# A two-layer network with local attention and experts on eight cores: the unit orders of all four engines, the fillers and the PSUM banks changed

## The chip, the cores and the metric

The kernel runs on the 8 cores of one Trainium2 chip. Each core computes one sequence of the batch of 8, and the cores do not speak to each other. The metric is the device time of the slowest core in microseconds (us). A core has five engines with a queue of instructions each: TensorE (PE, with its weight loads as PEld), VectorE (DVE), ScalarE (ACT), GpSimd (POOL) and SyncE (SP), which here only issues DMAs. Each works its queue in the written order, and they wait for each other by semaphores.

## The reference

For each of 8 sequences of 512 tokens with 128 channels:

```
x = x + hyena(layernorm(x))           # projection to 3 x 128, then two gated
                                      # causal convolutions, 256 taps, by FFT
y = layernorm(x)
for l in 0, 1:                        # local transformer, 8 heads of 64
    q, k, v = shift(y) @ wqkv[l]
    q, k = xpos(l2norm(q) * qs, l2norm(k) * ks)
    y = y + attention(q, k, v, windows of 64 and the one before) @ wo[l]
    h = layernorm(shift(y)) * g + b
    a, g = split(h @ w1[l] + b1)
    y = y + (a * gelu(g)) @ w2[l] + b2
x = x + y
x = x + attn1(layernorm(x))           # softmax row sums times v
x = x + experts(layernorm(x))         # 8 experts, top 2, hidden 256, relu
```

## The kernel before

A sequence is four tiles of 128 tokens, in two pairs. The work is written as about 640 units, such as `qkv(l, t, n)` for layer l, tile t and n = 1 (k), 0 (q), 2 (v). A unit has a part on each engine that it needs, and a table, `PROGRAM`, gives for each of TensorE, ScalarE, VectorE and GpSimd the order in which its parts stand. Only the name is in the table: the n-th `qkv` is the n-th key in a fixed list. Names with digits in this text are name and keys: qkv011 is layer 0, tile 1, k.

For TensorE each name also carries a digit for each of the PSUM banks it writes (8 banks). `take` makes the unit wait until the last user of that bank has been read, so a bank may add a wait, and the queue stands behind it.

The order of the work, with its lines in the profile:

- hyena: hyT (transposes of y, L531 and L533), hyV (projection, L543 and L546), spec (spectra of the filters, L569), cvA (forward transform, L581), cvB (inverse, L589 to L595), hyG (the gates, L557 and L560), hyO (L600). VectorE multiplies between cvA and cvB, and combines in cvC (behind cvB) and cvI (ahead of the second cvA); xadd adds to x. Then lnA and lnB, a layernorm over VectorE and GpSimd, and xT, a transpose (L610).
- layer: qkv (three matmuls, L491, L492 and L494; the third waits for the low part of the transposed input, hT_lo), ScalarE's square sq, VectorE's sum ssq and rope, ScalarE's rn (three small operations), GpSimd's rsum and kr, the transposes qkt (L626) and their copies on ScalarE, sim (scores, L633 and L648), mx on VectorE, ex (four exponentials) on ScalarE, pt (transposes and copies), av, nrm, ot, wo (L687). Then the shift and layernorm, sh (L695 to L699) and fl, the transpose fT (L706), w1 (gelu, its table is loaded by L813) and w2 (L724) with its sum on VectorE. xT of the next layer needs w2 of its pair.
- the end: zT, l1p, sc and av1 (the simple attention), gate, gT, gb, and exA and exB, two matmul groups for each of 16 pairs of a token pair and an expert (L792 is exB). VectorE adds each exB to x, and SyncE stores.
- `split`, on ScalarE and GpSimd, cuts weights in a high and a low part; nothing waits for one but the first use of its weight.
- `warm`, 72 units of TensorE on a tile of zeros (L521, two matmuls each): they compute nothing, and keep TensorE running.

Of the kernel before, what the change touches and what calls it, by code (L numbers as in the profile page):

```python
# [154 lines left out]

PROGRAM = {
    "tensor": """
        warm.0 warm.1 warm.2 warm.3 warm.4 warm.5 warm.6 warm.7 warm.0 warm.1 warm.2 hyT.34 warm.5 warm.6 warm.7 warm.0
        hyV.12 spec.3 cvA.5 hyG.6 cvB.01 hyG.2 warm.3 warm.5 spec.0 warm.7 cvA.3 warm.5 cvB.40 warm.5 warm.3 warm.1
        warm.4 warm.5 warm.3 warm.1 warm.4 warm.5 hyO.3 warm.0 warm.7 warm.1 warm.4 warm.5 warm.2 warm.6 warm.0 warm.7  # L160
        warm.1 warm.4 warm.5 xT.2 warm.6 qkv.3 qkv.0 xT.7 qkv.1 qkv.4 qkv.5 qkv.6 qkv.2 qkv.3 qkv.1 qkt.7 warm.6 qkv.0
        qkt.6 sim.74 qkv.5 qkv.6 qkt.1 qkt.2 pt.7 pt.3 sim.14 av.27 qkt.0 qkt.3 warm.2 pt.1 sim.20 pt.3 warm.5 warm.4
        ot.7 av.51 qkt.4 wo.3 qkt.7 ot.5 sim.21 wo.4 pt.3 sh.6 pt.7 warm.5 pt.0 warm.4 warm.2 warm.5 pt.1 av.43 fT.2
        av.57 ot.0 w1.1 w1.6 w1.4 ot.3 wo.2 wo.5 sh.0 w2.7 warm.1 xT.6 warm.3 warm.2 warm.5 warm.4 fT.1 qkv.7 qkv.3
        w1.2 w1.5 w1.0 qkv.4 qkv.6 w2.1 qkv.7 xT.2 qkt.5 qkv.0 qkv.3 qkv.1 qkt.6 qkv.4 qkt.2 qkv.0 sim.75 qkt.3 qkv.6
        sim.12 qkv.3 qkt.7 qkt.0 pt.5 pt.1 sim.76 pt.0 pt.2 av.51 av.02 ot.5 warm.1 pt.7 ot.0 wo.1 qkt.2 wo.5 qkt.0
        sh.1 sim.34 pt.2 warm.5 warm.0 av.67 fT.5 pt.0 pt.2 ot.3 w1.1 w1.6 w1.4 av.75 warm.0 w2.2 ot.1 wo.6 wo.3 warm.4
        warm.0 warm.7 zT.5 sh.2 l1p.16 sc.40 warm.3 fT.7 warm.5 warm.1 warm.6 warm.3 warm.2 warm.5 warm.1 warm.6 warm.3
        warm.2 w1.0 w1.4 w1.5 zT.1 w2.6 exA.3 exA.2 exA.7 exA.0 gate.4 zT.5 exB.1 l1p.63 exA.2 sc.70 exB.5 gT.4 exA.6
        gb.2 exB.4 exA.2 exB.3 exB.0 exA.7 exB.1 exB.6 zT.2 exB.5 gate.4 exA.3 exA.7 exA.0 exB.2 exA.1 exA.6 exA.5 gT.4  # L170
        exB.3 exA.7 gb.0 exB.1 exB.6 exA.4 exB.5 exB.0 exB.2 exB.3
    """,
    "scalar": """
        hyT sd spec cvB split masks split split spec split split cvB split split split split split split xT sq sq xT rn
        vc sq vc sq rn rn qkt sq rn qkt sq vc rn sq ex ex qkt qkt pt pt rn sq ex qkt qkt ex rn pt pt rn ot ex qkt vc
        qkt ot split ex ex ex pt pt pt pt split fT split ot w1 w1 ot w1 xT fT sq sq w1 w1 w1 rn sq rn sq xT vc vc rn
        qkt sq sq rn qkt qkt rn rn sq qkt ex sq ex ex qkt qkt ex pt pt pt pt ex rn ot rn ot vc vc qkt split qkt ex pt
        pt ex ex fT pt w1 pt w1 w1 ot ot zT l1p sc fT w1 w1 w1 zT exA exA exA exA zT l1p gate exA gT sc exA exA exA zT
        exA exA exA gate exA exA gT exA exA exA
    """,  # L180
    "vector": """
        lnA lnA lnB lnB bf sd cvB cvC cvI cvB cvC xadd lnA xadd lnB lnA xT lnB ssq rope xT ssq rope ssq rope ssq rope
        ssq rope mx mx rope ssq rope mx ssq nrm mx rope ssq nrm mx mx nrm nrm wo mx wo mx sh fl nrm nrm fT nrm nrm w1
        w1 wo wo w1 sh w2 fl xT fT rope w1 ssq w1 w1 ssq rope w2 rope ssq xT ssq rope rope ssq ssq rope mx mx rope mx
        rope mx ssq ssq mx nrm nrm nrm nrm mx wo wo sh mx mx fl nrm nrm fT w1 w1 w1 nrm add2 nrm w2 lnA wo lnB wo zT sh
        l1p fl sc av1 fT lnA w1 lnB w1 w1 add2 zT w2 lnA lnB zT gate sc gb l1p exB av1 exB lnA exB exB lnB exB zT exB
        exB exB gate gb exB exB exB exB exB exB exB exB
    """,
    "gpsimd": """
        lnA lnA split split split rope0 split split split lnA lnA rsum kr rsum kr rsum rsum kr kr rsum rsum kr kr split  # L190
        rsum rsum kr kr split split split split split sh split split fl sh fl rsum kr rsum rsum kr kr rsum kr rsum rsum
        kr kr rsum rsum kr kr sh fl split lnA sh fl lnA lnA lnA
    """,
}

# [1229 lines left out]
```

How the kernel before makes its waits and increments, by code:

```python
        @block.sync  # L451
        def _(sp):
            sp.dma_start(x[:, of_pair(0), :], x_rows[:, of_pair(0), :]).then_inc(x_in[0], 16)
            for name in packs:
                if name not in BESIDE:
                    sp.dma_start(pack_sb[name], pack_dram[name]).then_inc(loaded[name], 16)
            sp.wait_ge(setup_vec, 1)
            for l, t in TILES:
                sp.wait_ge(sem["v_sb"], n_of("v_sb", (l, t)))
                if l:
                    sp.wait_ge(sem["av_ps"], n_of("av_ps", (l - 1, min(t + 1, T - 1))))
                sp.dma_start(vskew[0:WIN, t], vv[0:WIN, t]).then_inc(v_moved[t], 16)
                if t < T - 1:
                    sp.dma_start(vskew[WIN:P, t + 1], vv[WIN:P, t]).then_inc(v_moved[t + 1], 16)
            for p in range(PAIRS):
                sp.wait_ge(sem["ex_x"], n_of("ex_x", (p, E - 1)))
                sp.dma_start(out_rows[:, of_pair(p), :], x[:, of_pair(p), :]).then_inc(out_done, 16)
            sp.wait_ge(out_done, 16 * PAIRS)
# [1 line left out]
        @block.tensor  # L472
# [4 lines left out]
            def need(name):  # L477
                if name not in seen:
                    seen.add(name)
                    pe.wait_ge(loaded[name], LOADED)
# [1 line left out]
            def need_split(name):  # L483
                if name not in seen:
                    seen.add(name)
                    pe.wait_ge(sem["w_lo"], n_of("w_lo", (name, len(pieces(name)) - 1)))
# [28 lines left out]
                if stage == "warm":  # L516
                    pe.wait_ge(setup_row, 1)
                    o = take(stage, key, "F")
```

## Time and profile before

| | |
|---|---|
| runs, us | 175.39, 177.46, 189.53; median 177.46 |
| span of the profiled execution | 172.7 on the page; cores 171.9 to 172.9 |
| TensorE busy | 160.7 us, 93% |
| VectorE, ScalarE, GpSimd | 120.7 (70%), 111.5 (65%), 69.5 us (40%) |
| chain that ended last | TensorE 59%, VectorE 13%, DMA 10%, ScalarE 9% |
| DMA | 11.38 MB, almost all before 34 us |

A span is shorter than a run's time by what lies around it. The busy time of TensorE is that of pipelined matmuls, so 93% is a queue that is nearly always occupied and not an array at its peak. Of this time the fillers (L521) hold 24.7 us.

### The profile page before, as it was taken

The page shows a single profiled execution, that of the slowest core. Times are in us where ns is not written, and L with a number is a line of the kernel's source. Part 1 is how long each engine was busy: PE and PEld are TensorE (multiplying, and loading weights), DVE is VectorE, ACT ScalarE, POOL GpSimd, SP SyncE. Part 2 cuts the span into 40 slices and gives each one's busy share as a digit, 9 for nine tenths or more (in the row PEclk, how much of TensorE's full clock was granted, in tenths as well). Part 3 has the DMA queues.
Part 4 walks back from the last instruction along what each step waited for, and adds up shares of the span by engine and source line. Part 5 has one row for each costly group of instructions (what it writes and reads, how often), then busy time and mean ns, then how long its engine had stood idle before and what let it go on. Part 6 is the DMA issues. An engine that isn't in the chain of part 4 may idle for free.

```text
span 172.7 us, 4332 instructions; the slowest of 8 cores (171.9 to 172.9 us)
## 1 busy us (share of the span) xinstructions
PE 160.7 (93%) x1532; PEld 141.3 (82%) x1532; DVE 120.7 (70%) x408; ACT 111.5 (65%) x291; POOL 69.5 (40%) x76
## 2 busy tenths in 40 slices
PE   6999988798899999989989999999998899999993
PEld 6988888576668989978947779878977798999992
DVE  4623939789989647557999966465586747988273
ACT  2120266178999999906899999896248377725630
POOL 0300199318998993831399944240131010010000
PEclk9999999999999999999999999999999999999999
DMA  6899999305020010000014000400000000001000
GB/s 137 216 301 316 313 337 325 147 0 123 21 46 0 4 31 4 4 4 0 0 25 104 0 0 4 96 0 4 2 0 0 6 0 0 0 4 32 0 0 30
DMA packets 3814, 11.38 MB, mean 66 GB/s; under 512 B 465, under 2 KB 1746, under 8 KB 3410
## 3 DMA queue, kind: packets, MB, share of 16 engines
q1 hardware_dynamic: 3376, 10.79, 21.8%
q10 hardware_dynamic: 418, 0.33, 0.8%
q8 instruction: 12, 0.20, 0.5%
...
HBM read 8.99 MB, written 0.26 MB: 54 GB/s over the span
## 4 chain that ended last, share of the span: by engine, by line
PE 59%; DVE 13%; DMA 10%; ACT 9%; issue 3%; POOL 2%; SPq 1%; DVEq 0%; ACTq 0%
DMA pack_attn<-in_attn 10%; PE ps L792 9%; PE ps L687 4%; PE ps L672 4%; PE ps L648 4%; PE ps L501 4%; PE ps L498 4%; PE ps L658 4%; PE ps L499 4%; PE ps L626 3%; PE ps L724 3%; ACT spectra L913 3%; PE ps L633 2%; PE ps L494 2%; PE ps L680 2%
## 5 line engine op out<-in xcount | busy, mean ns | idle before, releaser
L521 PE MATMUL ps<-still 128*128 128x256 f32 x144 | 24.7, 316 | 1.5 <-DVE qT L1007 1.5
L521 PEld LDWEIGHTS ps<-still 128*128 128x128 f32 x144 | 20.7, 212 | 1.6 <-DVE qT L1007 1.5
L1365 POOL TENSOR_TENSOR rs<-rs,neg_half 128x2 f32<-128x2 f32 x8 | 5.5, 694 | 35.2 <-DVE rs L1014 35.1
L991 ACT ACTIVATE pack_experts<-ps,pack_experts 128x256 f32<-128x256 f32 x32 | 12.6, 475 | 8.9 <-PE ps L501 6.7
L913 ACT ACTIVATE spectra<-ps,peak 128x128 f32<-128x128 f32 x64 | 18.2, 399 | 0.2
L792 PE MATMUL ps<-pack_experts 128*128 128x128 f32 x128 | 16.1, 276 | 0.0
L792 PEld LDWEIGHTS ps<-pack_experts 128*128 128x128 f32 x128 | 15.2, 192 | 0.7 <-issue 0.5
L1403 POOL TENSOR_TENSOR t<-t,ss 128x512 f32<-128x512 f32 x12 | 12.4, 1040 | 5.9 <-ACT ss L878 5.7
L1360 POOL TENSOR_TENSOR wqkv_lo<-pack_attn,wqkv_hi 128x512 fp32r<-128x512 f32 x6 | 7.6, 1275 | 15.1 <-ACT wqkv_hi L826 15.1
L1180 DVE TENSOR_REDUCE peak<-ps 128x4 f32<-128x512 f32 x16 | 10.6, 683 | 4.0 <-PE ps L648 4.0
L1146 DVE TENSOR_REDUCE ss<-sq 128x8 f32<-128x512 f32 x16 | 10.7, 677 | 0.7 <-ACT sq L863 0.6
L491 PE MATMUL ps<-wqkv_hi,hT_hi 128*128 128x512 f32 x24 | 10.5, 437 | 0.6 <-ACT hT_hi L850 0.6
L1332 DVE SCALAR_TENSOR_TENSOR x<-ps,lg,x 128x128 f32<-128x128 f32 x32 | 9.7, 345 | 1.9 <-PE ps L792 1.2
L813 ACT ACT_TABLE_LOAD x7 | 9.0, 1283 | 2.5 <-issue 2.4
L863 ACT ACTIVATE sq<-ps 128x512 f32<-128x512 f32 x16 | 9.5, 598 | 1.7 <-PE ps L494 1.5
L494 PE MATMUL ps<-wqkv_hi,hT_lo 128*128 128x512 f32 x24 | 9.8, 409 | 0.4 <-DVE hT_lo L1014 0.3
L1397 POOL TENSOR_TENSOR t<-t 128x512 f32<-128x512 f32 x8 | 10.2, 1280 | 0.0
L658 PE MATMUL ps<-pack_permute,spectra 128*128 128x128 f32 x64 | 9.7, 277 | 0.3 <-ACT spectra L913 0.2
L498 PE MATMUL ps<-zT_hi,e_w_hi 128*128 128x256 f32 x32 | 9.7, 304 | 0.0
L648 PEld LDWEIGHTS ps<-arena,qT 64*64 64x64 f32 x256 | 6.9, 133 | 3.2 <-ACT qT L901 2.5
L492 PE MATMUL ps<-wqkv_lo,hT_hi 128*128 128x512 f32 x24 | 9.5, 395 | 0.0
L923 ACT COPY pT<-ps 128x512 f32<-128x512 f32 x16 | 9.0, 635 | 0.6 <-PE ps L658 0.6
...
## 6 DMA issues: line engine op xcount, KB each, us to landing
...
```

What stands on the lines that cost most here:

```text
L491: mm(o, acts[0], weights[0], start=True, stop=False)
L494: return mm(o, acts[1], weights[0], start=False, stop=True)
L498: mm(o, weights[0], acts[0], start=True, stop=False)
L521: last = mm(o[:, 0:CP], still[:, 0:P], still[:, 0:CP], start=True, stop=True)
L648: last = mm(o[par][q, j * FRAME:j * FRAME + n_keys], qT[ring(stage, key)][d, j, q], keys, start=False, stop=j == HEADS // 2 - 1)
L658: last = tr(o[:, j * P:(j + 1) * P], src[:, par, j, :], ident)
L792: last = mm(o[:, n * D:(n + 1) * D], eh[ring("exA", key, 4)][:, c, n * P:(n + 1) * P], w["e_w2"][:, e, c, :], start=c == 0, stop=c == EH / ...
L913: last = activation(pr[g][:, par, j, :], o[:, j * FRAME:(j + 1) * FRAME], ACT.Exp, bias=peak[:, g, par, j:j + 1])
L991: activation(eh[ring("exA", key, 4)][:, c, :], bank(stage, key, "h")[:, c * CP:(c + 1) * CP], ACT.Relu, bias=w["e_b1"][:, e, c:c + 1]).the ...
L1146: v.reduce_sum(ss[:, g4, 0, of_heads], sq[:, of_heads, :], AX).then_inc(sem["ss"], 1)
L1180: v.tensor_reduce(peak[:, g, par, :], bank("sim", (l, t), par).rearrange("p (j k) -> p j k", k=FRAME), AX, ALU.max, negate=True).then_inc( ...
L1403: g_.tensor_tensor(t1[g4][:, n, :, :], t1[g4][:, n, :, :], ss[:, g4, 2, of_heads].unsqueeze(2).to_broadcast([P, HEADS, DH]), ALU.mult).the ...
```

## The change

All four orders in `PROGRAM` are written anew, and the banks with them. Each engine does the same units with the same instructions, and there are 72 fillers before and after. The core of the difference:

```
     "tensor": """
-        warm.0 warm.1 warm.2 warm.3 warm.4 warm.5 warm.6 warm.7 warm.0 warm.1 warm.2 hyT.34 warm.5 warm.6 warm.7 warm.0
...
+        warm.0 warm.1 warm.2 warm.3 warm.4 warm.5 warm.6 warm.7 warm.0 warm.1 warm.2 warm.5 hyT.72 hyG.7 hyV.60
...
```

Fillers by place (units): before hyT 11, now 12; between hyT and hyV 4, now none; around the convolutions 4, now 7; before hyO 9, now 6; before xT00 12, now 9; from there to the end of the kernel 32, now 38, of which the last 4 stand behind the last unit.

*TensorE, from the start to the first inverse transform.* The rows are L521 filler, L531 and L533 hyT, L543 and L546 hyV, L569 spec, L581 cvA, L557 and L560 hyG, L589 cvB (one line more in the changed kernel). Before:

```order
L533 MATMUL ps<-pack_permute,y 128x128
L521 MATMUL ps<-still 128x256 x8
L543 MATMUL ps<-qT 128x128
L546 MATMUL ps<-pack_mix,arena 128x128 x4
L569 MATMUL ps<-pack_filters 128x128 x8
L581 MATMUL ps<-arena,pack_dft 128x128 x4
L557 MATMUL ps<-qT 128x256 x2
L560 MATMUL ps<-pack_mix,arena 128x256 x2
L589 MATMUL ps<-arena,pack_dft 128x128 x4
```

Now:

```order
L534 MATMUL ps<-pack_permute,y 128x128
L558 MATMUL ps<-qT 128x256 x2
L561 MATMUL ps<-pack_mix,arena 128x256 x2
L544 MATMUL ps<-qT 128x128
L547 MATMUL ps<-pack_mix,arena 128x128 x4
L570 MATMUL ps<-pack_filters 128x128 x8
L582 MATMUL ps<-arena,pack_dft 128x128 x4
L522 MATMUL ps<-still 128x256 x6
L590 MATMUL ps<-arena,pack_dft 128x128 x4
```

hyG0 went from between cvA0 and cvB0 to directly behind hyT, where four fillers stood, and three fillers stand behind cvA0. Further on spec1 moved ahead of two fillers that stood on either side of it.

*TensorE, from the last wo of layer 0 to the first qkv of layer 1.* L687 is wo, L695 to L699 sh01, L724 w2 of pair 0, L610 xT10, L706 fT01. Before:

```order
L687 MATMUL ps<-pack_attn,oT 128x128 x4
L695 MATMUL ps<-y,pack_attn 128x128
L698 MATMUL ps<-edge,pack_attn 128x64
L699 MATMUL ps<-y,pack_attn 128x64
L724 MATMUL ps<-pack_ffn,pack_attn 128x128 x6
L521 MATMUL ps<-still 128x256 x2
L610 MATMUL ps<-pack_permute,y 128x128 x2
L521 MATMUL ps<-still 128x256 x8
L706 MATMUL ps<-pack_permute,fl 128x128 x2
```

Now:

```order
L688 MATMUL ps<-pack_attn,oT 128x128 x4
L725 MATMUL ps<-pack_ffn,pack_attn 128x128 x6
L696 MATMUL ps<-y,pack_attn 128x128
L699 MATMUL ps<-edge,pack_attn 128x64
L700 MATMUL ps<-y,pack_attn 128x64
L611 MATMUL ps<-pack_permute,y 128x128 x2
L522 MATMUL ps<-still 128x256 x6
```

w200 went ahead of sh01, a filler between w200 and xT10 is gone, and fT01 now comes behind two qkv units.

*ScalarE, the first feed-forward block.* L939 is fT00, L826 a weight split, L931 the copy of ot, L950 the gelu of w1. Before:

```order
L939 ACTIVATE hn_hi<-ps,pack_ffn 128x256
L939 ACTIVATE ps<-ps,pack_ffn 128x256
L826 CAST e_w_hi<-pack_experts 128x512
L931 COPY pack_filters<-ps 128x512
L813 ACT_TABLE_LOAD
L950 ACTIVATE pack_ffn<-ps,pack_ffn 128x256 x2
```

Now:

```order
L940 ACTIVATE hn_hi<-ps,pack_ffn 128x256
L940 ACTIVATE ps<-ps,pack_ffn 128x256
L814 ACT_TABLE_LOAD
L951 ACTIVATE pack_ffn<-ps,pack_ffn 128x256
L932 COPY pack_filters<-ps 128x512
L951 ACTIVATE pack_ffn<-ps,pack_ffn 128x256
```

The split is further back, and the table is loaded directly behind fT00. Other changes that the prediction speaks of: on ScalarE ex011 comes ahead of pt010 and the copies of qkt021 and qkt020 (before: behind the two qkt copies), ex110 and ex111 come behind pt100, qkt121, vc13, qkt120 and pt101, the square of tile 1 of layer 1 and vc10 come ahead of the second table load, and the last weight split comes behind ot12. In layer 1 TensorE takes av10 ahead of pt110 and pt111, and av11 behind ot10. On GpSimd the rope table is made ahead of the first weight splits, and later splits stand in layer 1 and not in layer 0.

## Rows read from the trace of the kernel before

**Rows 1.** The page's busy times, and core 0 in the list of cores
```profile
PE 160.7 (93%) x1532; PEld 141.3 (82%) x1532; DVE 120.7 (70%) x408; ACT 111.5 (65%) x291; POOL 69.5 (40%) x76
...
core 0: 172.9 us, clock 1.000
```

**Rows 2.** Stretches: length, busy us of PE, PEld, DVE, ACT, POOL; clock, DMA, GB/s
```profile
34.30:66.00 31.70, 30.08 (x337) 24.18 (x338) 25.97 (x64) 28.79 (x86) 24.93 (x24) 1.00 0.14 31
...
85.30:111.60 26.30, 25.82 (x318) 20.47 (x316) 21.11 (x54) 25.58 (x77) 17.41 (x17) 1.00 0.16 37
...
137.20:170.00 32.80, 32.80 (x270) 31.28 (x269) 22.58 (x101) 17.83 (x46) 1.38 (x2) 1.00 0.02 5
```

**Rows 3.** Timeline, TensorE: start, length, operation, count, [idle before and who ended it]
```profile
12.96 1.16 PE L581 MATMUL ps<-arena,pack_dft 128*128 128x128 f32 x8
14.05 1.13 PE L557 MATMUL ps<-qT 1*128 1x256 f32 x4
15.11 1.13 PE L560 MATMUL ps<-pack_mix,arena 128*128 128x256 f32 x4
16.07 1.05 PE L589 MATMUL ps<-arena,pack_dft 128*128 128x128 f32 x8
```

**Rows 4.** Timeline, VectorE: the products of cvB0, the end of cvI1
```profile
14.16 1.35 DVE L1014 TENSOR_TENSOR arena<-ps,spectra 128x512 f32<-128x512 f32 x3 [3.50 <-PE ps L581]
...
21.46 1.07 DVE L1014 TENSOR_TENSOR arena<-ps,arena 128x128 f32<-128x128 f32 x3
```

**Rows 5.** Timeline, TensorE: fillers behind hyT, and spec0
```profile
7.49 1.20 PE L521 MATMUL ps<-still 128*128 128x256 f32 x8
...
10.81 2.05 PE L569 MATMUL ps<-pack_filters 128*128 128x128 f32 x16 [0.62 <-DMA pack_filters<-in_filters]
```

**Rows 6.** Chain that ended last, 14 to 23 us: start, length, what
```profile
22.61 0.24 PE ps L521 x2
```

**Rows 7.** Timeline, TensorE: fillers, hyO, fillers, xT00
```profile
26.56 2.39 PE L521 MATMUL ps<-still 128*128 128x256 f32 x18
29.51 0.71 PE L600 MATMUL ps<-arena,pack_permute 128*128 128x128 f32 x4 [0.56 <-DVE arena L1014]
29.98 3.11 PE L521 MATMUL ps<-still 128*128 128x256 f32 x24
33.02 0.44 PE L610 MATMUL ps<-pack_permute,y 128*128 128x128 f32 x2
```

**Rows 8.** Timeline, GpSimd: the last weight split before layer 0
```profile
27.49 1.33 POOL L1360 TENSOR_TENSOR wqkv_lo<-pack_attn,wqkv_hi 128x512 fp32r<-128x512 f32 x1
```

**Rows 9.** Timeline, ScalarE: the four exponentials of ex011
```profile
54.72 1.19 ACT L913 ACTIVATE spectra<-ps,peak 128x128 f32<-128x128 f32 x4
```

**Rows 10.** Timeline, ScalarE: split, gelu table, w1002
```profile
69.66 0.62 ACT L826 CAST e_w_hi<-pack_experts 128x512 fp32r<-128x512 f32 x1
...
71.02 1.28 ACT L813 ACT_TABLE_LOAD   x1
...
73.51 0.48 ACT L950 ACTIVATE pack_ffn<-ps,pack_ffn 85x256 f32<-85x256 f32 x1
```

**Rows 11.** Timeline, TensorE: w200 and xT10
```profile
75.94 1.56 PE L724 MATMUL ps<-pack_ffn,pack_attn 128*128 128x128 f32 x12
...
78.02 0.44 PE L610 MATMUL ps<-pack_permute,y 128*128 128x128 f32 x2 [0.28 <-DVE y L1014]
```

**Rows 12.** Timeline, ScalarE: the table load behind w1012
```profile
84.06 1.28 ACT L813 ACT_TABLE_LOAD   x1
```

**Rows 13.** Timeline, ScalarE: vc12 and vc13, and the last split
```profile
107.46 1.08 ACT L885 COPY arena<-ps 128x512 f32<-128x512 f32 x2
...
108.89 0.65 ACT L826 CAST e_w_hi<-pack_experts 128x512 fp32r<-128x512 f32 x1
```

**Rows 14.** Timeline, TensorE: the first 11 fillers
```profile
1.46 4.92 PE L521 MATMUL ps<-still 128*128 128x256 f32 x22 [1.46 <-DVE qT L1007]
```

More of the change, by code:

```diff
@@ L157 @@
     "tensor": """
[L158 to L171, printed above, removed]
+        warm.0 warm.1 warm.2 warm.3 warm.4 warm.5 warm.6 warm.7 warm.0 warm.1 warm.2 warm.5 hyT.72 hyG.7 hyV.60
@@ new lines @@
+        spec.3 cvA.5 warm.1 warm.4 warm.1 cvB.32 hyG.0 spec.1 warm.6 warm.5 cvA.6 warm.2 warm.2 cvB.31 warm.2
+        warm.2 warm.4 warm.3 warm.2 warm.2 hyO.4 warm.7 warm.6 warm.2 warm.3 warm.0 warm.1 warm.7 warm.4 warm.1
+        xT.0 warm.5 warm.5 qkv.7 warm.4 qkv.2 warm.0 xT.1 qkv.4 qkv.0 warm.6 warm.3 warm.7 qkv.3 qkv.4 qkt.7
+        qkv.6 qkv.5 qkv.2 qkt.0 warm.1 sim.74 qkt.1 qkv.2 warm.0 warm.3 warm.6 qkt.1 qkv.0 pt.6 pt.1 sim.54
+        av.13 qkt.6 qkv.7 pt.2 qkt.1 ot.3 pt.5 sim.40 av.26 qkt.5 wo.2 qkt.1 ot.4 sim.53 wo.1 pt.0 sh.1 pt.5
@@ new lines @@
+        warm.6 pt.2 warm.0 pt.7 av.43 fT.1 av.25 ot.0 w1.6 w1.3 ot.5 w1.2 wo.1 wo.7 w2.5 sh.2 xT.7 warm.1 warm.1
+        warm.3 qkv.0 qkv.7 fT.4 qkv.2 qkv.5 w1.1 w1.4 w1.0 warm.2 warm.7 qkv.1 warm.2 w2.0 warm.3 xT.4 qkv.6
+        qkt.0 qkt.3 qkv.5 qkv.7 qkv.6 qkv.2 qkt.3 sim.51 qkt.4 qkv.3 sim.07 qkt.5 pt.6 qkv.4 qkt.3 pt.6 sim.15
+        av.23 pt.6 pt.4 ot.7 warm.3 av.30 qkt.2 pt.7 ot.3 wo.1 wo.4 qkt.1 pt.2 sh.4 sim.30 warm.5 warm.5 av.61
+        fT.2 warm.4 pt.3 pt.7 ot.4 w1.1 w1.2 w1.6 av.10 w2.5 ot.0 wo.7 warm.2 wo.2 zT.1 sh.0 l1p.67 sc.45 fT.6
@@ L172 @@
+        warm.0 warm.2 warm.2 warm.2 warm.5 warm.5 w1.5 w1.6 w1.0 warm.2 zT.1 warm.2 warm.4 w2.2 exA.1 exA.7
+        exA.4 gate.3 exA.5 zT.1 exA.0 l1p.75 exB.2 exB.1 sc.67 gT.0 exA.3 gb.4 exA.0 exB.5 exB.4 exB.6 exA.3
+        exB.7 exB.5 zT.0 exB.4 exA.3 exA.2 gate.6 exA.0 exA.6 exA.2 exA.5 exB.7 exB.3 gT.0 exB.1 gb.0 exA.6
+        exA.5 exB.2 exB.6 exB.0 exB.4 exB.6 warm.3 warm.7 warm.1 warm.2
     """,
     "scalar": """
-        hyT sd spec cvB split masks split split spec split split cvB split split split split split split xT sq sq xT rn
@@ L175 @@
[L175 to L179, printed above, removed]
+        hyT sd spec cvB split spec split cvB split split split split split masks split split xT split sq sq xT
@@ new lines @@
+        vc rn rn sq sq split vc sq qkt rn qkt vc rn sq qkt ex ex qkt sq rn pt pt rn sq ex ex pt qkt qkt rn pt ot
+        rn ex qkt qkt vc ot ex ex pt ex pt pt split pt fT w1 ot w1 ot w1 split xT sq fT sq vc split w1 sq w1 w1
+        rn rn sq xT rn qkt vc sq qkt rn sq vc qkt rn rn qkt sq ex sq ex pt qkt vc qkt pt ex ex rn pt pt ex ot rn
+        qkt ot ex pt qkt pt ex ex fT w1 pt pt w1 w1 ot split ot zT l1p sc fT w1 w1 w1 zT exA exA exA zT exA l1p
+        gate exA gT exA sc exA exA zT exA exA exA exA gate gT exA exA exA exA
@@ L180 @@
     """,
     "vector": """
[L182 to L185, printed above, removed]
@@ L186 @@
-        l1p fl sc av1 fT lnA w1 lnB w1 w1 add2 zT w2 lnA lnB zT gate sc gb l1p exB av1 exB lnA exB exB lnB exB zT exB
-        exB exB gate gb exB exB exB exB exB exB exB exB
+        lnA lnA lnB lnB bf sd cvB cvC cvI cvB cvC xadd lnA xadd lnB lnA xT lnB rope ssq ssq rope xT ssq rope
+        rope ssq rope mx mx rope ssq ssq rope ssq mx mx nrm nrm rope ssq mx nrm mx nrm mx wo wo mx sh fl nrm nrm
+        fT nrm nrm w1 w1 w1 wo wo w2 sh xT fl rope fT ssq rope w1 w1 w1 ssq rope w2 ssq ssq xT rope rope ssq ssq
@@ L188 @@
+        rope mx mx rope rope mx mx ssq mx nrm nrm ssq mx nrm nrm wo wo sh mx mx fl nrm nrm fT add2 w1 w1 w1 nrm
+        nrm w2 lnA wo lnB wo zT sh fl sc l1p add2 av1 fT lnA w1 lnB w1 w1 zT w2 lnA lnB zT gate sc l1p gb exB
+        av1 lnA exB exB lnB exB exB zT exB exB gate exB gb exB exB exB exB exB exB exB exB
     """,
     "gpsimd": """
-        lnA lnA split split split rope0 split split split lnA lnA rsum kr rsum kr rsum rsum kr kr rsum rsum kr kr split
-        rsum rsum kr kr split split split split split sh split split fl sh fl rsum kr rsum rsum kr kr rsum kr rsum rsum
@@ L192 @@
-        kr kr rsum rsum kr kr sh fl split lnA sh fl lnA lnA lnA
+        lnA lnA rope0 split split split lnA lnA split rsum kr rsum kr rsum kr rsum kr rsum kr rsum kr rsum split
+        rsum kr kr split sh fl split split sh fl split rsum rsum kr kr rsum kr rsum kr rsum split kr rsum kr
+        rsum split kr split rsum kr split sh fl split split lnA sh fl lnA lnA lnA
     """,
```

## Prediction

> **What bounds the kernel now.** I read the page's busy times first, then the stretches by engine, then each engine's timeline, unit by unit. Times here are of core 0, the slowest, whose span is 172.9 us [rows 1]. TensorE has matmuls under way for 93% of the page's span, no other engine for more than 70%. The stretches say the same thing with a change of second: from 34.3 us, where the first qkv unit starts, to 66 and again from 85.3 to 111.6 ScalarE is busy 28.8 of 31.7 and 25.6 of 26.3 us beside a full TensorE, and from 137.2 to 170.0 TensorE alone is full, 32.8 of 32.8 [rows 2]. So the end is set by TensorE's queue, which runs strictly in written order, and in the two attention stretches by ScalarE's as well. The fillers (warm) are in that queue too: a filler is 0.26 us (3.11 us for 12 units [rows 7]), and where the real unit behind it is not ready it costs nothing. I look for three things: real work that another unit blocks, a wait that moves, and fillers that stand before a unit that is ready.
>
> **The first stretch, up to the first qkv unit.** The table for cvA0 arrives by DMA, cvA0 starts at 12.96, and VectorE makes its first product from 14.16 to about 14.85 (one third of three operations with 1.35 us, the first being the longest). cvB0 needs that product, but TensorE is then in hyG0, which takes 14.05 to 16.07, 1.13 and 1.13 us, so cvB0 starts at 16.07 [rows 3, 4]. After the change hyG0 stands directly behind hyT, where now four fillers run from 7.49 and TensorE later idles 0.62 us for the filter table, until 10.81 [rows 5]. Its 2.1 us at 7.4 to 9.6 push hyV (about 1.2 us) to about 10.9 and spec0 by at most 0.2 us; spec0's 16 matmuls in 2.05 us then end before cvA0's table is there, so this edit costs nothing at cvA0. Behind cvA0 come three fillers, 0.72 us, which end at about 14.6, before the product is ready. cvB0 therefore starts at about 14.9 rather than 16.2 (in issue time): **1.3 us**.
>
> What follows keeps it. cvB0, VectorE's cvC0 and cvI1 are a chain; hyG1 behind cvB0 ends at about 19.1, before cvC0 wants its second half. Now cvA1 also stands behind two fillers, spec1 and one more filler, the last with 0.24 us up to 22.85 [rows 6], while VectorE was ready at 22.53 [rows 4]. With spec1 ahead of two fillers they end at about 21.3, and VectorE is ready at 21.2: another **0.1 us**. From cvA1 to the first qkv unit the chain is VectorE's: 0.56 us idle before hyO at 29.51, then 12 fillers that end just when xT00 may start at 33.02 [rows 7]. Afterwards 6 fillers stand before hyO and 9 behind it, so TensorE idles about 1.3 us before hyO and some 0.4 us behind it, at no cost in time. GpSimd does the rope table ahead of the three weight splits, and its last piece of this stretch now starts at 27.49 [rows 8]; earlier weights are not waited for, the first qkv unit comes 5 us later. This term is 1.4 us, between 0.9 (GpSimd or a late row of weights takes some back) and 1.6.
>
> **Layer 0 attention.** The same units with the same durations, and 9 fillers in place of 6 up to pt010 (2 and 2 around the first qkv units, 3 in qkv01, 1 and 3 around sim00). ScalarE pairs its copies differently: the square of qkv011 comes after two rn units, and ex011 (four exponentials, 1.19 us) comes before the copies of qkt021 and qkt020, for which sim02 waits [rows 9]. Followed unit by unit with the durations of before, sim00 ends 0.9 us earlier against the first qkv unit, sim02 1.0 us later, and ex020 stands within 0.2 us of where it is, since two rn units and ot00 lie before it on ScalarE in either order. One weight split less stands ahead of ex021, so that sim03 is 0.4 and fT00 about 0.8 us early.
>
> **The layer boundary.** ScalarE now does a split (0.62), the ot02 copy and only then the load of the gelu table (1.28), and w1002 starts at 73.51 [rows 10]. Afterwards the table is loaded straight behind fT00; with fT00 0.9 us early, w1002 ends near 72.6, 1.4 us earlier. TensorE takes w200 before sh01 instead of behind it: now sh01 ends and w200 runs 75.94 to 77.50, and xT10 starts at 78.02 [rows 11]. Afterwards w200 can run from about 73.8 and xT10 at about 75.9: **2.1 us** at this place, with sh01 only 0.2 us earlier, as 0.75 us of its 0.95 go to w200.
>
> **Layer 1.** How much of the 2.1 us lives? The FFN of pair 1 hangs on sh01, so ScalarE's next table load, now at 84.06 [rows 12], moves by only 0.45 us. From there ScalarE has no gap until pt121, in either order. It has three pieces less in that stretch: the square of tile 1 and the copy vc10 are done earlier, and the last split (0.65) is done later [rows 13]. A copy is 0.54 (two in 1.08 [rows 13]), so 1.7 us less, and 2.1 us would be the gain if ScalarE alone decided. But ex110 stands behind five copies afterwards, about 1.2 us later, pt111 ends where it ends now, and av11, wo10, wo11, sh10 and sim13 follow on TensorE; sim13 ends about 0.5 us early. Then the gelu table again comes directly after fT10, and the two pt copies after the first w1 unit: w1100 is 1.3, w1102 0.7 and w210 0.9 us early. From there to exA00 the order hardly moves; the six fillers (before: ten) end before w1110 is ready, so they cost nothing in either order. I take 1.0 us for the whole of layer 0 to layer 1, between 0.3 and 2.1.
>
> **The tail.** The same 16 exA, 16 exB and small units without a filler among them; TensorE was full for 32.8 us [rows 2] and has the same to do. exB07 waits perhaps 0.2 us for VectorE. The four fillers behind exB17 lie beside VectorE's last 0.6 us and the store. Zero, between 0 and +0.5.
>
> **Sum.** 172.9 - 1.4 - 1.0 = 170.5 us of span. The lowest run shown, 175.39, is 2.5 us more than the span, which I take as what lies around it, so the profiled execution would be 173.0. The median shown, 177.46, is 2.1 us above the lowest; with a third run at 189.53 the level of an ordinary run is uncertain, and I take the mean of the two low ones, 176.4, less 2.4: **174.0 us**. Its own range, from the bounds of the two terms, is 172.5 to 175.5.
>
> **Two rules weighed.** *Idle time and the clock.* The trace grants core 0 its full clock throughout [rows 1], and only the fillers at the start show the other level: 22 matmuls in 4.92 us against 24 in 3.11 us later [rows 7, 14], 1.2 against 2.4 GHz. The Trainium skill, TensorE: Matmul & The Clock Gate, section on the clock gate, says that activity releases the throttle and idleness brings the low level back. By that rule fewer fillers before hyO speak against the change. *The shared port.* xadd0 reads two SBUF tensors, and afterwards starts near 28.1, while GpSimd's last split of the stretch, 1.33 us long [rows 8], ends at about 27.3. The Trainium skill, SBUF, section on its two sides, says that such a VectorE operation and a GpSimd one exclude each other for a whole instruction. By that rule a split that comes 1 us later than I work out takes up to 1.3 of the 1.4 us back. The trace of before has GpSimd idle at that place, so no row here tests it.
>
> **Rivals.** *The boundary gain lives whole* (15%). For it: ScalarE is the fuller queue in layer 1 and loses 1.7 us of work. Against it: ex110 is put behind five copies. 172.9 - 1.4 - 2.1 = 169.4 of span, 172.9 us. *The attention orders eat the boundary gain* (25%): exponentials before the copies that sim02 waits for, and the late ex110, cost 1.2 us each, if TensorE's queue passes them on rather than hiding them, which my unit walk has hidden in part. Then the sum is -1.4 + 0.2 to -1.4 + 1.4: 175.2 to 176.4 us, no change. *The clock falls* (7%): TensorE stands idle 1.3 us before hyO, not 0.56. A unit then costs about 1.7 to 2 times as much [rows 7, 14]. To be 2% slower the 2.4 us and 3.5 more must be lost, which is 6 us, so some 12 us of full queue at the low level; one spell of 4 us costs 2 us and ends at no change. Price of the case that decides: 180 us. Against it: idle gaps of 0.6 us [rows 5, 7] cost nothing so far. *Nothing arrives* (8%): a later DMA than that of core 0 hides the first term, 175 to 177. The forecast itself has 45%.
>
> **Chances.** Two per cent is 3.5 us, about what a measurement of this kernel can tell from no change. Faster by over 2%: the first rival and the low side of the forecast, 26%. Slower by over 2%: the clock and a block in a queue that I have missed, 9%. Within: 65%. The range takes in both neighbours of the forecast, 171.3 to 177.3 us.
>
> **What would show it.** Right: TensorE's cvB0 within 2 us of cvA0's start; first qkv unit near 32.9 us; w200 before sh01 with xT10 3.5 us earlier than at 78.02; ScalarE's table load near 82.2; sim13 about 2 us earlier than now; exB units in an unbroken row at the end. Wrong: a granted clock under 1 after 27 us; filters or the rope table later than TensorE wants them; a TensorE wait of over 1 us ahead of sim02, av11 or exB07; a busy GpSimd beside xadd0.

## The result, and the profile after

| | before | after |
|---|---|---|
| runs, us | 175.39, 177.46, 189.18, 189.53; median 183.32 | 176.94, 178.86, 179.54, 180.78; median 179.2 |
| ratio after / before | | 1.018, 95% interval 1.011 to 1.025 |
| predicted | | 174.0 (171.3 to 177.3) |

The changed kernel is 1.1 to 2.5% slower, so that it is slower is clear, and whether by more than 2% is not. The prediction had it 2% faster. In some executions, whatever the kernel, two or more cores run at a mean clock of 0.82 to 0.93; the ratios leave such executions out, and the counts and means of cores below leave out such cores.

The page of the changed kernel, its first row, its engines, its clock by slices of 4.5 us and its chain (before: TensorE 160.7 us, [rows 1]):

```profile
span 179.0 us, 4332 instructions; the slowest of 8 cores (172.5 to 179.0 us)
...
PE 167.4 (94%) x1532; PEld 145.0 (81%) x1532; DVE 120.5 (67%) x408; ACT 111.3 (62%) x291; POOL 69.9 (39%) x76
...
PEclk9955899999999999999999999999999999999999
...
PE 57%; ACT 23%; issue 7%; DVE 5%; DMA 4%; POOL 2%; ACTq 0%; POOLq 0%; DVEq 0%
```

TensorE does the same 1532 matmuls in 6.7 us more, and the clock row has a 5, 5, 8 where it should have nines. The list of cores tells the two effects apart:

```profile
core 0: 173.2 us, clock 1.000
core 1: 177.0 us, clock 0.981
core 2: 172.6 us, clock 1.000
core 3: 175.0 us, clock 0.990
core 4: 179.0 us, clock 0.971
```

Cores 0 and 2 are within 0.3 us of before's 172.9. Cores 1, 3 and 4 are 2 to 6 us longer, each with a mean clock below 1. A run's time is that of its slowest core, and in all four runs at least one core had a mean clock of 0.97 to 0.99.

**The core that lost its clock.** Core 4, by stretches (length, busy us of PE, PEld, DVE, ACT, POOL; clock, DMA, GB/s), and TensorE's timeline there:

```profile
5.60:9.00 3.40, 1.53 (x13) 1.29 (x11) 2.19 (x7) 0.74 (x2) 0.24 (x1) 1.00 1.02 291
9.00:19.20 10.20, 10.07 (x35) 8.18 (x36) 0.42 (x1) 0.37 (x1) 1.11 (x1) 0.50 0.98 326
```

```profile
9.13 2.07 PE L558 MATMUL ps<-qT 1*128 1x256 f32 x4 [1.99 <-DMA pack_mix<-in_mix]
...
15.72 3.62 PE L570 MATMUL ps<-pack_filters 128*128 128x128 f32 x16
19.13 1.10 PE L582 MATMUL ps<-arena,pack_dft 128*128 128x128 f32 x8
```

hyG0 stands directly behind hyT and waits 1.99 us for the DMA of its weights. From 9.0 us the granted clock is 0.50, which is 1.2 GHz, up to 19.2 us: spec0's 16 matmuls take 3.62 us where they took 2.05 [rows 5]. The first qkv unit then starts at 39.3 us, 5.9 later than the 33.4 that is the mean of the five cores at full clock. The trace records 6.8 us of half clock in core 1 (first qkv unit 3.9 us late) and 3.4 us in core 3 (1.9 us late).

**The core at full clock.** Core 0, TensorE, against [rows 3, 5]:

```profile
6.74 0.41 PE L534 MATMUL ps<-pack_permute,y 128*128 128x128 f32 x1
...
8.12 1.10 PE L558 MATMUL ps<-qT 1*128 1x256 f32 x4 [0.33 <-ACT arena L830]
...
11.62 1.95 PE L570 MATMUL ps<-pack_filters 128*128 128x128 f32 x16
13.40 1.06 PE L582 MATMUL ps<-arena,pack_dft 128*128 128x128 f32 x8
14.21 1.10 PE L522 MATMUL ps<-still 128*128 128x256 f32 x6
15.24 1.16 PE L590 MATMUL ps<-arena,pack_dft 128*128 128x128 f32 x8
...
28.77 0.71 PE L601 MATMUL ps<-arena,pack_permute 128*128 128x128 f32 x4 [0.50 <-DVE arena L1015]
```

cvB0 follows cvA0 after 1.84 us, not 3.11, as predicted; but cvA0 itself is 0.44 us late. The first qkv unit starts at 33.55 (before 34.29), 0.74 us early. ScalarE and TensorE at the layer boundary, against [rows 10, 12] and [rows 11]:

```profile
69.00 1.28 ACT L814 ACT_TABLE_LOAD   x1
...
72.23 0.47 ACT L951 ACTIVATE pack_ffn<-ps,pack_ffn 85x256 f32<-85x256 f32 x1
...
83.94 1.28 ACT L814 ACT_TABLE_LOAD   x1
```

```profile
73.82 1.50 PE L725 MATMUL ps<-pack_ffn,pack_attn 128*128 128x128 f32 x12
...
75.84 0.44 PE L611 MATMUL ps<-pack_permute,y 128*128 128x128 f32 x2
```

xT10 is 2.2 us early and the second table load only 0.1. Two stretches of core 0, against [rows 2]:

```profile
85.30:111.60 26.30, 25.11 (x318) 20.68 (x317) 19.88 (x51) 24.57 (x74) 19.81 (x20) 1.00 0.12 28
137.20:170.00 32.80, 32.80 (x269) 31.07 (x268) 22.86 (x101) 17.87 (x46) 1.38 (x2) 1.00 0.02 6
```

ScalarE idles 1.7 of the 26.3 us of layer 1's stretch, not 0.7, and nearly all of it at the stretch's end. It copies pt121 at 110.01 (before: 112.25) and then waits 2.05 us for the maximum of sim13:

```profile
110.01 0.59 ACT L924 COPY pT<-ps 128x512 f32<-128x512 f32 x1
112.65 1.67 ACT L914 ACTIVATE spectra<-ps,peak 128x128 f32<-128x128 f32 x6 [2.05 <-DVE peak L1181]
```

So that places can be compared whatever the start was, the next table has the end of each unit on TensorE, us behind the start of the first qkv unit, worked out from the timelines of one core at full clock for each kernel (before and changed: core 0). The cores of these two kernels at full clock agree within 0.15.

```
                 sim00  sim02  sim03  fT00   sh01   xT10   xT11   sim13  w210   exA00   exB17
before           12.04  22.12  28.56  34.41  41.81  44.16  52.94  77.33  87.27  103.84  135.73
changed          11.28  23.46  28.62  34.40  42.39  42.73  53.57  78.32  87.86  104.40  136.72
difference       -0.76  +1.34  +0.06  -0.01  +0.58  -1.43  +0.63  +0.99  +0.59   +0.56   +0.99
```

So a core at full clock gains 0.74 at the start and loses 0.99 behind it, which is the 0.3 us between 172.9 and 173.2. The rest of the loss is the clock.

### The profile page after: what moved, and what is told of

Same layout as the page of the kernel before. It is cut to its first block, busy times and chain, and to the rows that moved or that the text cites. A ratio compares the mean times of both kernels' runs of the same rounds, so it can differ in the third digit from the quotient of the medians.

```text
span 179.0 us, 4332 instructions; the slowest of 8 cores (172.5 to 179.0 us)
## 1 busy us (share of the span) xinstructions
PE 167.4 (94%) x1532; PEld 145.0 (81%) x1532; DVE 120.5 (67%) x408; ACT 111.3 (62%) x291; POOL 69.9 (39%) x76
## 4 chain that ended last, share of the span: by engine, by line
PE 57%; ACT 23%; issue 7%; DVE 5%; DMA 4%; POOL 2%; ACTq 0%; POOLq 0%; DVEq 0%
PE ps L793 8%; ACT spectra L914 6%; DMA pack_mix<-in_mix 4%; PE ps L522 4%; PE ps L499 4%; PE ps L502 3%; PE ps L688 3%; PE ps L500 3%; PE ps L570 3%; ACT sq L864 3%; PE ps L673 2%; ACT pT L924 2%; PE ps L495 2%; ACT ss L877 2%; PE ps L558 2%
## 5 line engine op out<-in xcount | busy, mean ns | idle before, releaser
L522 PE MATMUL ps<-still 128*128 128x256 f32 x144 | 27.4, 316 | 3.1 <-DVE qT L1008 1.5
L522 PEld LDWEIGHTS ps<-still 128*128 128x128 f32 x144 | 21.7, 208 | 5.7 <-issue 3.8
L793 PEld LDWEIGHTS ps<-pack_experts 128*128 128x128 f32 x128 | 14.9, 192 | 0.2 <-ACT pack_experts L992 0.2
L673 PEld LDWEIGHTS ps<-vskew,pT 128*64 128x64 f32 x128 | 8.1, 138 | 2.3 <-ACT pT L924 1.8
L673 PE MATMUL ps<-vskew,pT 128*64 128x65 f32 x128 | 9.1, 224 | 0.7 <-ACT pT L924 0.4
```

Source lines behind the costliest of these rows:

```text
L522: last = mm(o[:, 0:CP], still[:, 0:P], still[:, 0:CP], start=True, stop=True)
L673: last = mm(o[q, j * (DH + 1):(j + 1) * (DH + 1)], weights[:, par, j, q], values[:, t, 2 * j + par, :], start=True, stop=True)
L793: last = mm(o[:, n * D:(n + 1) * D], eh[ring("exA", key, 4)][:, c, n * P:(n + 1) * P], w["e_w2"][:, e, c, :], start=c == 0, stop=c == EH / ...
```

## The experiments

My theories after this reading: (A) the four fillers behind hyT covered TensorE's wait for ScalarE's copy and for the DMA, and it is for want of them that some cores lose their clock; (B) the 0.99 us come from the orders behind the start, at places that can be undone one by one. Rival to (A): the half clock is chance and strikes any order.

**Start alone, and body alone.**

```
 before, with the start of the changed kernel (e1_start_only)
-        ... warm.2 hyT.34 warm.5 warm.6 warm.7 warm.0 hyV.12 spec.3 cvA.5 hyG.6 cvB.01 ...
+        ... warm.2 warm.5 hyT.72 hyG.7 hyV.60 spec.3 cvA.5 warm.1 warm.4 warm.1 cvB.32 ...
 changed kernel, with the start of before (e2_old_start): the reverse
```

> The kernel before, with TensorE's order changed up to xT00 alone (banks and fillers of that part too, 66 fillers in all); the other three engines and the rest of TensorE as before. Theory C (the start lets the clock fall): one to five of the 8 cores show a mean granted clock of 0.97 to 0.99 and are 1.7 to 6 us longer than the others, with the low stretch between 9 and 20 us; the slowest core is 2 to 5 us over before. The undisturbed cores are 0.7 us shorter than before (172.0). Theory O (the attention orders cost the time, and low clocks are chance): clocks like those of before, all cores 0.7 us shorter, slowest core 172.2.

> The changed kernel, with TensorE's order up to xT00 put back (78 fillers in all); everything else as changed. Theory C: the granted clock is 1.0 on all cores, the spread of the cores is back to 1 us, and the span is that of before plus the 1.0 us that the changed attention and end lose: 173.9. Theory O: cores with low clock as in the changed kernel, slowest core 175 to 179.

Measured: e1_start_only 1.034 (1.029 to 1.040) of before, more than the changed kernel's 1.018. That rests on two runs, 180.08 and 181.16, each with one core at clock 0.971:

```profile
core 2: 178.2 us, clock 0.971
```

e2_old_start took 175.18 us, ratio 1.003 (1.0005 to 1.005), and not one of its 60 cores fell below full clock. Cores at full clock: before 171.97 us in the mean, e1_start_only 171.8, e2_old_start 173.0. So the start holds most of the slowdown of the run, and it is the clock; the body costs 1.0 us.

**The fillers alone.**

```
 before (e3_no_fillers)
-        ... warm.2 hyT.34 warm.5 warm.6 warm.7 warm.0 hyV.12 spec.3 ...
+        ... warm.2 hyT.34 hyV.12 spec.3 ...
 changed kernel (e4_fillers_back)
-        ... warm.5 hyT.72 hyG.7 hyV.60 ...
+        ... warm.5 hyT.72 warm.5 warm.6 warm.3 warm.4 hyG.7 hyV.60 ...
```

> The kernel before without the four fillers between hyT and hyV (68 in all), nothing else. Theory C1 (these fillers hold the clock up): low stretches in some cores as in the changed kernel, slowest core 2 to 5 us longer. Theory C2 (it is hyG0's wait ahead of hyV, not the missing fillers): clock 1.0 everywhere, span 172.9 as before.

> The changed kernel with four fillers put back between hyT and hyG0 (76 in all). Theory C1: the clock stays at 1.0 on all cores; cvA0 starts about 0.8 us later than in the changed kernel, so all cores are near 173.9, and the slowest core loses its 2 to 5 us. Theory C2: the clock still falls in some cores.

e3_no_fillers, whose only edit is that the four fillers are gone, has no ratio, but its cores tell: 14 of 34 had a mean clock of 0.98 to 0.99, where before's on the same chip were 2 of 82. Two of them, of one execution (the mean of the cores at full clock is 171.8):

```profile
core 1: 173.0 us, clock 0.990
core 4: 173.4 us, clock 0.990
```

e4_fillers_back: 176.17 us, ratio 1.011 (1.005 to 1.017), 1 core of 32. Its cores at full clock are 173.75 in the mean, 0.75 over e2_old_start: hyG0 behind four fillers starts at 8.7, and cvA0 only at 14.0.

**Eleven fillers, then hyT, then two or four.** Both are before with the changed start:

```
-        ... warm.2 warm.5 hyT.72 hyG.7 hyV.60 ...
+        ... warm.2 hyT.72 warm.5 warm.6 hyG.7 hyV.60 ...                 (e11_eleven_two)
+        ... warm.2 hyT.72 warm.5 warm.6 warm.3 warm.4 hyG.7 hyV.60 ...   (e12_eleven_four)
```

> Before, with the changed kernel's TensorE start up to xT00, but 11 fillers ahead of hyT rather than 12, and two fillers between hyT and hyG0. Theory (fillers there hold the clock, and the twelfth filler is 0.4 us of delay at the low level): all cores at clock 1.0, first qkv unit at about 33.0 us in core 0 (before 34.3, with the changed start 32.9), spans about 171.6 to 172. Rival (four are needed, two leave a gap beside hyT's copy): one to three cores with clock under 1 and with half the clock for 3 to 10 us behind the first stretch, these cores 2 to 6 us longer, ratio to before above 1.

> As e11_eleven_two, but with all four fillers between hyT and hyG0. Theory: the clock holds in all cores as in e4_fillers_back; hyG0 starts about 0.4 us later than in e1_start_only, spec0 still ends ahead of cvA0's table or 0.3 us behind it, first qkv unit at 33.0 to 33.6 in core 0, so 0.7 to 1.3 us faster than before: ratio 0.993 to 0.996. Rival: the fillers push hyV and spec0 past cvA0's table, cvA0 comes later than 13.4 and the gain is 0 to 0.3 us.

e11_eleven_two: 174.63 us in the one run in which all cores kept their clock, then 177.6, 178.4 and 178.69, each with one core of the eight at 0.981, so its rival was right: two fillers do not hold the clock in every core. The first qkv unit came at 33.6 in the mean, not near 33.0. e12_eleven_four: 175.58, ratio 1.000 (0.993 to 1.007). Its rival was right as well: cvA0 comes at 13.9 in the mean of the cores (before 12.6), which gives the 1.27 us back, and the first qkv unit at 34.0 (before 33.9). Counted over all runs, cores whose clock was below 0.996:

| fillers between hyT and the next unit | cores below full clock | kernels |
|---|---|---|
| none | 32 of 96 | changed, e1, e3 |
| two | 3 of 32 | e11 |
| four | 11 of 634 | before, e2, e4, e5 to e9, e12, e15, e16 |

e10, e13 and e14 have the four fillers too and are not in the table, since cores of theirs lose the clock at another place, told in the last section. Two fillers and four are not told apart on one chip: e11 has 3 cores of 32, e12 has 1 of 32.

That the fillers keep the clock holds, and the rival falls. With none, 14 of the 15 runs have a core below full clock. That they do it by covering a wait, the other half of (A), is not shown, for the idle gap alone doesn't decide it. Core 7 of e2_old_start waited as long as core 4 above, but behind four fillers, and kept its clock; core 3 of the changed kernel waited 0.30 us, less than core 0's 0.33, and lost it for 3.4 us:

```profile
6.92 1.20 PE L521 MATMUL ps<-still 128*128 128x256 f32 x8
10.03 0.45 PE L543 MATMUL ps<-qT 1*128 1x128 f32 x2 [1.91 <-DMA pack_mix<-in_mix]
```

```profile
8.25 1.10 PE L558 MATMUL ps<-qT 1*128 1x256 f32 x4 [0.30 <-ACT arena L830]
```

**Undoing one engine's order in the body.** All on e2_old_start, to keep the clock out of it:

```
 e5_exponentials, ScalarE: ex110 and ex111 forward as before (VectorE: mx110 ahead of rope130)
-        ... sq ex pt qkt vc qkt pt ex ex rn ...
+        ... sq ex ex pt qkt vc qkt ex pt rn ...
 e6_shift_first, TensorE and VectorE: sh01 ahead of w200 as before
-        ... wo.7 w2.5 sh.2 xT.7 ...
+        ... wo.7 sh.2 w2.5 xT.7 ...
 e7_copies_first, ScalarE: the copies of qkt021 and qkt020 ahead of ex011
-        ... sq ex ex pt qkt qkt rn ...
+        ... sq ex qkt qkt ex pt rn ...
 e8_all_three: the three together
```

> The changed kernel with TensorE's old start (e2_old_start), and in layer 1 ScalarE does ex110 directly behind ex101 and ex111 directly behind the copy of qkt120, as before the change; VectorE does mx110 ahead of rope130, which ex110 needs. Theory T1 (the late exponentials cost the time in layer 1): from the first qkv unit to exA00 0.7 to 1.0 us less than e2_old_start, span 172.2 against 173.0, time 174.5. Rival T3 (ScalarE's queue is full there, so that a change of its order only moves the wait): within 0.2 us of e2_old_start.

> e2_old_start with sh01 ahead of w200 again, on TensorE and on VectorE. Theory T2 (w200 ahead of sh01 holds pair 1's feed-forward up, and with it ScalarE's next table load): xT10 0.7 us later than in e2_old_start, the table load behind w1012 0.6 us earlier, exA00 0.6 us earlier, time 174.7. Rival (the early xT10 is what counts): 0.5 us or more longer.

> e2_old_start with the copies of qkt021 and qkt020 ahead of ex011 and pt010 on ScalarE, as before the change. As the other ScalarE work before ex020 is the same, sim02 ends 1.0 to 1.3 us earlier and ex020 by 0.2 us; sim03, sh01 and exA00 within 0.3 us of e2_old_start. If the delay of sim02 is passed on, they are 1 us earlier and the time 174.3.

> e5_exponentials, e6_shift_first and e7_copies_first together. T1 and T2 both true: 1.3 to 1.6 us less than e2_old_start, time 173.9, 0.5 to 1 us faster than the kernel before. If ScalarE's queue bounds layer 1: 0.6 us less, level with the kernel before.

What is compared are the cores at full clock. Each edit alone made the end 1.1 to 1.3 us later than e2_old_start (exB17 at 137.9 to 138.0 against 136.7), and the three together 3.7. The expected gains are not there. In the traces of e5 and e7 another engine, still in the order cut to the change, waits instead. In e5_exponentials TensorE still has av10 ahead of pt110, and ScalarE, free of ex110 early, waits for it; in e7_copies_first TensorE waits for ex011 instead of for the copies:

```profile
104.06 1.07 ACT L923 COPY pT<-ps 128x512 f32<-128x512 f32 x2 [1.05 <-PE ps L658]
```

```profile
55.66 0.66 PE L658 MATMUL ps<-pack_permute,spectra 128*128 128x128 f32 x4 [1.28 <-ACT spectra L913]
```

In e6_shift_first sh01 was 0.7 us earlier, as wanted, but xT10, xT11 and the end were 1.3 later. (B) falls in this form. What can be undone is a stretch on all engines at once.

**Undoing a stretch.** e9_tail_back has before's order behind w211, e10_boundary_back between fT00 and xT11, e13_cut_feed from fT00 to the end, e14_cut_second from xT11 to the end. Two of the seams, on TensorE:

```
 e9_tail_back
-        ... w2.2 exA.1 exA.7 exA.4 gate.3 exA.5 zT.1 ...
+        ... w2.2 exA.3 exA.2 exA.7 exA.0 gate.4 zT.5 ...
 e10_boundary_back
-        ... wo.1 wo.7 w2.5 sh.2 xT.7 ...
+        ... wo.2 wo.5 sh.0 w2.7 warm.1 xT.6 ...
```

> The changed kernel with the TensorE start of before (the kernel of run e2_old_start), and behind w211 the order of before on all engines. My theory: the last part has cost 0.43 us by its order alone (exA00 to the end of exB17: 32.3 us in the changed kernel, 31.9 before), so this stretch takes 31.9 again and an undisturbed core's span is 0.4 us under that of e2_old_start (some 172.1 us for core 0). Rival, the loss sits in banks or in what VectorE still has to do when exA00 starts, not in the order behind w211: the stretch stays at 32.3.

> The changed kernel with the TensorE start of before, and the order of before on all engines between fT00 and xT11. Theory: sh01 and with it rn101 come 0.6 us late only since w200 stands ahead of sh01, so sh01 comes back to 41.8 us behind the first qkv unit (42.4 in the changed kernel), xT10 goes from 42.7 to about 44, rn101 from 52.6 to 51.9, and the end is 0.3 to 0.6 us earlier. Rival, as the runs with a single engine's order changed back have shown: the orders in front of this stretch and behind it are cut to the new one, and a seam costs more than it brings: end 0.5 to 1.3 us later. Second rival: the loss ahead of fT00 stands, and sh01 stays at 42.4 whichever unit is first.

> TensorE start of before; from the first qkv unit to fT00 the order of the changed kernel on all engines, and from fT00 on the order of before. One seam only. Theory (the first 0.6 us of the loss arises in layer 0's attention, where ScalarE's exponentials stand ahead of the copies that sim02 waits for, and is passed on by mx02, nrm01 and ex02): sh01 about 0.2 to 0.6 us later against the first qkv unit than before (41.8), and the end of exB17 (135.7 before) 0.2 to 0.6 us later. Rival: up to fT00 nothing is lost, since sim03 and fT00 come as early as before, and the end is within 0.1 us of before's; then the loss arises behind fT00 alone.

> The same with the seam at xT11: the order of the changed kernel from the first qkv unit to xT11, that of before from there on. With it and e9_tail_back the loss of 1.0 us is told by place: 0.3 us lies behind w211. Theory: rn101 is 0.6 us late at the seam, and layer 1 in before's order keeps this 0.6, end of exB17 at 136.3 behind the first qkv unit (before 135.7, changed 136.7). Rival: layer 1's new orders gave some of it back and the seam stands alone: end at 136.6 or later.

```
                 sh01   xT10   xT11   sim13  exA00   exB17
changed          42.39  42.73  53.57  78.32  104.40  136.72
e9_tail_back     42.37  42.71  53.55  78.31  104.42  136.42
e10              42.07  44.42  55.32  81.96  108.06  140.38
e13              42.05  44.40  55.29  79.67  106.14  138.03
e14              42.38  42.72  53.56  79.12  105.60  137.48
```

The row of e13 is that of its one core at full clock. The ratios to before are 1.008 (0.997 to 1.018) for e9, 1.027 (1.017 to 1.037) for e10 and 1.009 (1.005 to 1.014) for e14; e13 has none. In e10 and e14 they hold falls of the clock too (18 cores of 28 and 12 of 38), which the table leaves out. e9_tail_back: exA00 to exB17 is 32.0 us, 0.3 less than in the changed kernel, so the tail's order costs 0.3 (0.4 was expected). e14: before's layer 1 behind the changed boundary is 0.8 us slower than the changed one, so its rival was right. e10 ends 3.7 us behind the changed kernel and e13 2.3 us behind before, and the rows show a flaw of my cut. Units that had not been done by fT00 fell together behind it, among them eight weight splits of GpSimd (8.7 us; my expectations below, on the mended cuts, say nine and 8.1), and its small operation of sh01 stood behind them (e13_cut_feed, core 0, GpSimd and VectorE; e10's order has the same splits there):

```profile
70.10 2.53 POOL L1360 TENSOR_TENSOR wqkv_lo<-pack_attn,wqkv_hi 128x512 fp32r<-128x512 f32 x2
72.59 1.53 POOL L1360 TENSOR_TENSOR w_lo<-pack_ffn,w_hi 128x512 fp32r<-128x512 f32 x2
74.08 1.01 POOL L1360 TENSOR_TENSOR l_w_lo<-pack_l,l_w_hi 128x392 fp32r<-128x392 f32 x1
75.05 3.75 POOL L1360 TENSOR_TENSOR e_w_lo<-pack_experts,e_w_hi 128x512 fp32r<-128x512 f32 x3
78.75 0.71 POOL L1390 TENSOR_TENSOR rs<-rs,neg_half 128x2 f32<-128x2 f32 x1
```

```profile
79.50 0.31 DVE L1215 TENSOR_SCALAR fl<-y,mv,rs 128x64 f32<-128x64 f32 x1 [2.46 <-POOL rs L1390]
```

So an engine that is busy for 40% of the span can still hold all others, when work that nobody waits for stands ahead of a 0.7 us unit that all wait for. Both were run again, with all splits where the changed kernel has them:

```
 e15_cut_feed_mended: e13_cut_feed, ScalarE's and GpSimd's splits placed as in the changed kernel
 e16_boundary_mended: e10_boundary_back likewise, GpSimd wholly as in the changed kernel; ScalarE at fT00
-        ... fT split split ot w1 w1 ot w1 xT ...
+        ... fT ot w1 w1 ot w1 split xT ...
```

> e13_cut_feed with its seam mended: every weight split of ScalarE and GpSimd stands behind the same unit as in the changed kernel (in e13_cut_feed GpSimd had nine splits, 8.1 us, in a row ahead of its small operation of sh01, and VectorE waited 2.46 us for that). Theory: what layer 0's attention loses is 0.24 us at sh01, and with the seam gone the end of exB17 is 0.2 to 0.4 us later than before's 135.7 behind the first qkv unit. Rival, the orders fit only as wholes: end at 136.5 or later, with a new wait of over 0.5 us that the trace names.

> e10_boundary_back with its seam mended in the same way: TensorE, ScalarE and VectorE in before's order from fT00 to xT11, all of GpSimd and all weight splits as in the changed kernel. Theory: of the 0.6 us by which sh01 is late in the changed kernel, 0.3 comes from w200 ahead of it; sh01 at 42.1 and rn101 some 0.3 us earlier than in the changed kernel, end of exB17 at 136.3 to 136.4 behind the first qkv unit (changed: 136.7). Rival, as in e6_shift_first: xT10 and xT11 come 1.3 us later and layer 1, cut to the early xT10, passes that on: end at 137.5 or later.

```
                 sh01   xT10   xT11   sim13  exA00   exB17
before           41.81  44.16  52.94  77.33  103.84  135.73
e15              41.94  44.29  53.06  77.97  104.46  136.35
e16              41.91  44.25  53.02  79.63  105.72  138.04
```

e15_cut_feed_mended has the changed order for layer 0's attention and before's from there on: that attention costs 0.12 us at sh01 and at xT11, not 0.6. The end is 1.7 us earlier than in e13, so the row of splits had cost at least that. Its cores at full clock are 172.6 us, before's in the same comparison 172.0. The other 0.5 us arise on ScalarE at one place, where the mended cut has put a split between two copies (core 5):

```profile
87.65 0.59 ACT L885 COPY arena<-ps 128x512 f32<-128x512 f32 x1
88.14 0.62 ACT L826 CAST e_w_hi<-pack_experts 128x512 fp32r<-128x512 f32 x1
88.66 0.59 ACT L885 COPY arena<-ps 128x512 f32<-128x512 f32 x1
```

0.52 us later there, ScalarE stays 0.52 later up to sim13, and the end with it. e16 shows what the changed boundary is worth to the changed layer 1: with sh01 first, xT11 is 0.5 us early, yet the end is 1.3 us later than in the changed kernel. Its xT10 comes 1.5 us later than the one that layer 1 was ordered for, and TensorE has two waits for VectorE's rope that it has not in the changed kernel (core 0). Its rival was right.

```profile
87.13 0.47 PE L491 MATMUL ps<-wqkv_hi,hT_hi 128*128 128x512 f32 x1 [1.02 <-DVE t L1014]
...
90.61 0.47 PE L491 MATMUL ps<-wqkv_hi,hT_hi 128*128 128x512 f32 x1 [0.56 <-DVE t L1014]
```

## Why the prediction was wrong, step by step

**The start, -1.4 us: the interval right, its beginning wrong.** "cvB0 therefore starts at about 14.9 ... 1.3 us" held as an interval, 1.27 us less between cvA0 and cvB0. The step that failed is "this edit costs nothing at cvA0". It took hyG0 to run at 7.4 to 9.6. It waits for ScalarE's copy until 8.12, and the twelfth filler, at the low clock, had put hyT at 6.74 rather than 6.33. hyG0, hyV and spec0 are 5.28 us in a row from there, so cvA0 starts at 13.40. The 0.1 us of cvA1 is not there: cvB0 to cvA1 is 6.62 us in both. Core 0: 0.74 of 1.4 us. In the kernel before, core 0 was also a core whose filters came late; over the cores at full clock cvA0 was 12.6 before and 13.3 after, and the first qkv unit 0.5 us early. On one chip the start alone gave 0.2 us of span (171.8 against 171.97). The rival "nothing arrives" was half right, but for TensorE's own queue, not a DMA.

**The clock, 7%: the step that cost the most.** What a spell costs was about right: I put 12 us at the low level at 6 us, and core 4 lost 5.9 in 10.2 us. The place was wrong: I looked at the 1.3 us before hyO, where the wait turned out as 0.50 and the clock stayed. Even my sign for it, a clock under 1 after 27 us, would have missed the fall at 9.0. So that the rival's 180 us lies near the 179.2 measured is in good part luck. The step that failed is that the four fillers behind hyT were costed at nothing: only their time was weighed, and not what they do for the clock. Without them (e3) 14 cores of 34 fell, and put back (e4) all but 1 of 32 kept their clock. That "idle gaps of 0.6 us" had "cost nothing so far" was read on core 0 alone, with those fillers in place, and for one core where the time is the slowest of eight. The Trainium skill, TensorE: Matmul & The Clock Gate, section on the clock gate, says that idleness brings the low level back; the runs agree, with 32 cores of 96 against 11 of 634, though not core by core.

**Layer 0, -0.4 to -0.8 at sim03 and fT00: absent.** sim00 was 0.76 early (0.9 predicted) and sim02 1.34 late (1.0), so the rival "the attention orders eat it" was right at this place; but sim03 and fT00 came as before. The weight split that stands no longer ahead of ex021 gained nothing: with all of this attention's order in place, e15 is 0.12 us late at sh01. The count of fillers was off as well: from xT00 to pt010 there are 11 in place of 3, not 9 in place of 6.

**The boundary.** xT10 was 1.43 us early against the first qkv unit (2.1 predicted). sh01, from which pair 1 hangs, was to be 0.2 early and was 0.58 late, of which 0.45 is the boundary's order (42.37 against 41.9 in e16); sh01 ahead of w200 alone gave 0.7 (e6). The second table load, predicted 0.45 early, came 0.62 late on that count.

**Layer 1, -1.0 us: measured +0.56 at exA00.** sim13 was to be 0.5 early and was 0.99 late. The step that failed is "pt111 ends where it ends now": its copy ended 1.5 us later against the first qkv unit. Of this 1.07 is the table load, 0.62 late for 0.45 early, which ScalarE passes on, as it never idles between the load and pt111. So av11 came 1.34 late, and sim13 with it. ScalarE itself was 1.5 us early at pt121 (2.1 if it alone decided), and lost that in the 2.05 us that it waits for sim13. The early xT10 is not a gain that was lost: layer 1's new order needs it, as e16 shows.

**The tail, 0 to +0.5:** 0.43, and e9 puts 0.3 of it to the order. I took zero. **The range:** the bounds of the two terms, 1.2 to 3.7 us, give 172.7 to 175.2, and 175.7 with the tail, where I wrote 172.5 to 175.5. **The shared port:** GpSimd's split ended before xadd0, which took 0.29 us as before; the rule was not put to the test.

The sum then is, for core 0, 172.9 - 0.74 + 0.56 + 0.43 = 173.2, and for a run 2 to 6 us more by the slowest core. With the fillers in place e2_old_start took 175.2 and e4_fillers_back 176.2, inside the range; the clock put the kernel outside. No version that I ran beats before; the best, e11_eleven_two, had 0.2 us less in cores at full clock (172.17 against 172.36), and loses its clock in 3 cores of 32. What makes one core fall and its neighbour not, at the same gap, stays open, and so does which of layer 1's edits takes and which gives: from xT11 to exA00 they come to a gain of 0.07 us.
